# Six layer norms of a four-layer transformer tower computed with features on partitions

## The edit

Six of the eight norms (attention0, experts0, recurrent1, regrouped2, routed2, heads3) are done with features on partitions: `z` lies in four chunks of 408 columns (416 in experts0), each with the first half of the tokens on partitions 0 to 63 and the second half on partitions 64 to 127. The closing products have their operands exchanged, so that they write `z` in that form; their weights are centred ahead (`centred_weights`) or a product with a centring matrix is made. The variance is a product of the squares with a matrix of 1/64, which leaves it on all 64 partitions of a token; root, reciprocal and scaling run on chunks of 128 partitions by 408 columns, and the scaling writes `feat` (or `x_stacked`) itself. No tile is transposed. single_expert1, which needs the old activation by tokens, transposes `feat` on TensorE and copies it to `tok` on ScalarE. regrouped2 adds the old activation by a product with the identity, and its transposes of `mixed` become products with the identity. single_expert1 and experts3 keep their norms. `flat_norm` and the transposing parts of `centred_norm` go.

The core of the diff in the stages:

```diff
@@ attention0 @@
+            def close(g):
+                pe.wait_ge(mix_copied, g + 1)
+                c, r = g % 4, g // 4
+                cols, y = slice(g * GCOLS, (g + 1) * GCOLS), bank(2 + c)[D * r:D * r + D, 0:GCOLS]
+                nc.tensor.matmul(y, W["a0o"][:], mixT[:, cols], start=True, stop=False)
+                mm = nc.tensor.matmul(y, keep[:], feat[:, cols], start=False, stop=True)
+                if r:
+                    mm.then_inc(z_done, 1)
             scores(0)
             scores(1)
+            pe.wait_ge(weights_set, 1)
             for g in range(GROUPS):
                 turn_probs(g)
                 if g + 2 < GROUPS:
                     scores(g + 2)
                 mix(g)
-                if g >= 1:
-                    close(g)
-            close(GROUPS)
+                if g >= 1 and g != 4:
+                    close(g - 1)
+            pe.wait_ge(pT_copied, GROUPS)
+            close(3)
+            pe.wait_ge(s_read, GROUPS)
+            for c in range(3):
+                variance(pe, c)
+            close(GROUPS - 1)
+            variance(pe, 3)
...
@@ experts @@
+        if turn:
+            begin_norm, norm_vector, norm_scalar, variance = feature_norm(name + "n_", ctx, range(4), range(4, 8), centred,
+                                                                          COLS, HALF_T)
+        else:
+            begin_norm, norm_vector, norm_scalar, tok_done = centred_norm(name + "n_", ctx, z, centred, (1, 2))
...
-            for j in range(HT):
-                mm = nc.tensor.matmul(bank(0, 4)[:, j * P:(j + 1) * P], total[:, j * P:(j + 1) * P],
-                                      centre[:].rearrange("p r f -> p (r f)"), start=True, stop=True)
-                if j in (7, HT - 1):
-                    mm.then_inc(centred, 1)
-            norm_tensor(pe)
+            if turn:
+                def centre_of(c):
+                    nc.tensor.matmul(bank(c)[:, 0:COLS], centre[:].rearrange("p r f -> p (r f)"),
+                                     total[:, c * COLS:(c + 1) * COLS], start=True, stop=True).then_inc(centred, 1)
+                centre_of(0)
+                centre_of(1)
+                variance(pe, 0)
+                centre_of(2)
+                variance(pe, 1)
+                centre_of(3)
+                variance(pe, 2)
+                variance(pe, 3)
...
@@ recurrent1 @@
+                c, r = (groups - 1) % 4, (groups - 1) // 4
+                cols, y = slice((groups - 1) * GCOLS, groups * GCOLS), bank(4 + c)[D * r:D * r + D, 0:GCOLS]
+                nc.tensor.matmul(y, c_plus[:], x_re[:, cols], start=True, stop=False)
+                nc.tensor.matmul(y, c_minus[:], x_im[:, cols], start=False, stop=False)
+                mm = nc.tensor.matmul(y, keep[:], feat[:, cols], start=False, stop=True)
+                if r:
+                    mm.then_inc(z_done, 1)
...
             close(GROUPS - 1)
+            pe.wait_ge(bu_read, GROUPS)
+            for c in range(3):
+                variance(pe, c)
             close(GROUPS)
+            variance(pe, 3)
...
+            centred_weights(chain, sums, c_plus[:], c_minus[:], keep[:])
+            nc.vector.memset(spare[:], 0.0).then_inc(weights_set, 1)
...
@@ single_expert1 @@
+            pe.wait_ge(gelu_done, 2 * len(CHUNKS))
+            for t in range(TILES):
+                mm = nc.tensor.transpose(bank(0, 4)[:, t * D:(t + 1) * D], feat[0:D, t * P:(t + 1) * P], ident[0:D, 0:D])
+            mm.then_inc(old_done, 1)
...
+            act.wait_ge(old_done, 1)
+            nc.scalar.copy(tok[:].rearrange("p t f -> p (t f)"), bank(0, 4)[:, 0:TILES * D]).then_inc(tok_set, 1)
...
@@ regrouped2 @@
+            def centre_of(c):
+                pe.wait_ge(t_copied, 4 + c + 1)
+                for r in range(2):
+                    cols = slice(r * T // 2 + c * GCOLS, r * T // 2 + (c + 1) * GCOLS)
+                    mm = nc.tensor.matmul(bank(c)[D * r:D * r + D, 0:GCOLS], centre[:], feat[0:D, cols], start=True, stop=True)
+                mm.then_inc(z_done, 1)
             for g in range(GROUPS):
                 if g >= 2:
                     pe.wait_ge(t_copied, g - 1)
+                y = bank(4 + g % 2)[0:D]
+                nc.tensor.matmul(y[:, 0:GCOLS], ident[0:D, 0:D], feat[0:D, g * GCOLS:(g + 1) * GCOLS], start=True, stop=False)
                 for j in range(GROUP):
-                    mm = nc.tensor.transpose(bank(4 + g % 2)[0:D, j * S:(j + 1) * S], mixed[:, :, g * GROUP + j],
-                                             ident[0:S, 0:S])
+                    mm = nc.tensor.matmul(y[:, j * S:(j + 1) * S], mixed[:, :, g * GROUP + j], ident[0:S, 0:S],
+                                          start=False, stop=(j == GROUP - 1))
                 mm.then_inc(t_done, 1)
-            pe.wait_ge(t_copied, GROUPS)
-            turn_to_tokens(pe, z, mixT).then_inc(z_done, 1)
+                if g == 0:
+                    pe.wait_ge(centre_set, 1)
+                if g >= 5:
+                    centre_of(g - 5)
+            centre_of(3)
+            for c in range(4):
+                variance(pe, c)
...
@@ routed2 @@
-            for t in range(TILES):
-                cols = slice(t * P, (t + 1) * P)
-                nc.tensor.matmul(z[:, t], h2[:, cols], out_w[:], start=True, stop=False)
-                mm = nc.tensor.matmul(z[:, t], feat[:, cols], keep[:], start=False, stop=True)
-                if t in READY_AT:
-                    mm.then_inc(z_done, 1)
-            norm_tensor(pe)
+            def close(c):
+                for w, x in ((out_w, h2), (keep, feat)):
+                    for r in range(2):
+                        cols = slice(r * T // 2 + c * GCOLS, r * T // 2 + (c + 1) * GCOLS)
+                        mm = nc.tensor.matmul(bank(c)[D * r:D * r + D, 0:GCOLS], w[:], x[:, cols],
+                                              start=(w is out_w), stop=(w is keep))
+                mm.then_inc(z_done, 1)
+            close(0)
+            close(1)
+            variance(pe, 0)
+            close(2)
+            variance(pe, 1)
+            close(3)
+            variance(pe, 2)
+            variance(pe, 3)
...
@@ heads3 @@
-            for j in range(HT):
-                mm = nc.tensor.matmul(bank(0, 4)[:, j * P:(j + 1) * P], total[:, j * P:(j + 1) * P],
-                                      centre[:].rearrange("p r f -> p (r f)"), start=True, stop=True)
-                if j in (7, HT - 1):
-                    mm.then_inc(centred, 1)
-            norm_tensor(pe)
+            def centre_of(c):
+                nc.tensor.matmul(bank(c)[:, 0:GCOLS], centre[:].rearrange("p r f -> p (r f)"),
+                                 total[:, c * GCOLS:(c + 1) * GCOLS], start=True, stop=True).then_inc(centred, 1)
+            centre_of(0)
+            centre_of(1)
+            variance(pe, 0)
+            centre_of(2)
+            variance(pe, 1)
+            centre_of(3)
+            variance(pe, 2)
+            variance(pe, 3)
```

More of the change, by code:

```diff
@@ L546, in norm @@
         ctx.close()
-    def flat_norm(name, ctx, first_bank, z_ready):
+    def feature_norm(name, ctx, z_banks, var_banks, z_ready, cols, half, stack=None, space=None):
         mark = lambda n: sem(name + n, ctx)
[L551 to L555, removed]
-        eps, spare = sb(name + "eps", [P, 1], F32, ctx), sb(name + "spare1", [P, 1], F32, ctx)
[L557 to L562, removed]
@@ L564, in begin @@
         def begin(dve):
             nc.vector.memset(eps[:], LN_EPS).then_inc(eps_set, 1)
[L567 to L588, removed]
@@ L590, in on_scalar @@
-        def on_scalar(act):
[L591 to L597, removed]
+            nc.vector.memset(one_64th[:], 0.0).then_inc(mean_set, 1)
+            dve.wait_ge(mean_set, 1)
@@ L602, in on_scalar @@
             square(1)
-            root(0)
+            take_root(0)
             square(2)
[L605 to L617, removed]
@@ L648, in attention0 @@
         high, total = local("high", [S, 2, GROUP]), local("total", [S, 2, GROUP])
-        mixT = local("mixT", [D + 1, TP])
+        mixT = local("mixT", [D + 1, T])
+        keep, sums0, weights_set = local("keep0", [P, D]), local("sums0", [P, 2]), mark("weights_set")
         proj_done, proj_copied, v_done, v_copied, m_done = (mark(n) for n in ("proj_done", "proj_copied", "v_done", "v_copied", "m_done"))
@@ L654, in attention0 @@
         padded_clear = mark("padded_clear1")
-        z = psum[:, 2 * BANK:2 * BANK + TILES * D]
+        begin_norm, norm_vector, norm_scalar, variance = feature_norm("n0a_", ctx, range(2, 6), (0, 1, 6, 7), z_done, GCOLS, T // 2)
         block = ctx.enter_context(nc.Block())
@@ L757, in _ @@
                 nc.scalar.copy(mixT[0:D, g * GCOLS:(g + 1) * GCOLS], bank(6 + g % 2)[0:D, 0:GCOLS]).then_inc(mix_copied, 1)
+            norm_scalar(act)
         @block.gpsimd
@@ L781, in _ @@
             wait_weights(dve, "attn0")
+            begin_norm(dve)
```

(91 more changed lines are left out.)

34 lines of the change are left out of this document (13 added, 21 removed).

## The program it belongs to

```python
def _layernorm(x, axis=-1, eps=1e-05):
    m = jnp.mean(x, axis=axis, keepdims=True)
    v = jnp.var(x, axis=axis, keepdims=True)
    return (x - m) / jnp.sqrt(v + eps)
...
    h = _L0_tok_ref(x, ...)
    h = _layernorm(h + _L0_attn_ref(h, ...), axis=-1)   # attention0
    h = _layernorm(h + _L0_ffn_ref(h, ...), axis=-1)    # graph_gates, experts0
    h = _layernorm(h + _L1_attn_ref(h, ...), axis=-1)   # recurrent1
    h = _layernorm(h + _L1_ffn_ref(h, ...), axis=-1)    # single_expert1
    h = _layernorm(h + _L2_attn_ref(h, ...), axis=-1)   # regrouped2
    h = _layernorm(h + _L2_ffn_ref(h, ...), axis=-1)    # routed2
    h = _layernorm(h + _L3_attn_ref(h, ...), axis=-1)   # heads3
    h = _layernorm(h + _L3_ffn_ref(h, ...), axis=-1)    # experts3
    return h
```

## The kernel as it stood

| | |
|---|---|
| time, median of 3 runs | 1196.36 us (1191.72 to 1197.21) |
| profiled execution | 1190.95 us, span 1189.2 us |
| granted TensorE clock in it | 0.832 of full speed |
| TensorE matmul, busy | 897.6 us (75%) |
| VectorE, busy | 787.6 us (66%) |
| ScalarE, busy | 340.0 us (29%) |
| GpSimd, busy | 203.4 us (17%) |

### Its profile

How to read it: one execution, slowest core, us unless ns; L and a number is a source line. 1 busy time by engine, 2 the same in 40 slices (tenths; PEclk the granted TensorE clock), 3 DMA queues, 4 the chain that set the end, 5 groups by cost and what they waited for, 6 DMA issues and landing times. The chain is left out here.

```text
span 1189.2 us, 18369 instructions
## 1 busy us (share of the span) xinstructions
PE 897.6 (75%) x7177; PEld 641.6 (54%) x7177; DVE 787.6 (66%) x1532; ACT 340.0 (29%) x541; POOL 203.4 (17%) x193
## 2 busy tenths in 40 slices
PE   0998297954988894674666984557899899878996
PEld 0887257953877774233464533454588455533332
DVE  6898935245888886676983697954332688625556
ACT  3434032121111111421004102032421566564551
POOL 2000050005777770000000471000000000000000
PEclk9999597556999998787757897755895799977998
DMA  9860003001000110003102300000000000000001
GB/s 213 149 115 17 1 4 92 19 0 15 9 8 8 8 8 0 1 1 89 54 0 54 90 0 1 1 1 1 1 1 1 1 2 2 2 1 1 1 1 29
DMA packets 47539, 29.66 MB, mean 25 GB/s; under 512 B 22376, under 2 KB 46952, under 8 KB 47208
## 3 DMA queue, kind: packets, MB, share of 16 engines
q1 hardware_dynamic: 43368, 27.31, 10.4%
q0 software_dynamic: 4096, 1.32, 1.6%
HBM read 27.51 MB, written 1.10 MB: 24 GB/s over the span
## 5 line engine op out<-in xcount | busy, mean ns | idle before, releaser
L987 POOL DMA_INDIRECT got<-node_table,idx x128 | 128.8, 1006 | 37.4 <-issue 34.0
L1033 PE MATMUL psum<-placed,is_lo 128*128 128x260 f32 x512 | 120.6, 395 | 16.3 <-DVE placed L1115 16.3
L1033 PEld LDWEIGHTS psum<-placed,is_lo 128*128 128x128 f32 x512 | 99.0, 196 | 35.1 <-DVE placed L1115 19.8
L321 PE MATMUL psum<-hi_masks,lo_masks 128*128 128x128 fp8e4 x1024 | 60.1, 223 | 26.5 <-DVE hi_masks L405 26.5
L1115 DVE TENSOR_TENSOR placed<-is_hi,psum 128x2080 f32<-128x2080 f32 x32 | 72.8, 2317 | 2.5 <-DVE psum L1108 2.2
L321 PEld LDWEIGHTS psum<-hi_masks,lo_masks 128*128 128x128 fp8e4 x1024 | 59.4, 100 | 27.8 <-DVE hi_masks L405 26.9
L1380 ACT ACTIVATE e_hidden<-psum,w_f3b 128x832 f32<-128x832 f32 x64 | 58.1, 951 | 47.2 <-PE psum L1323 47.2
L309 PE MATMUL psum<-by_col,w_tok 64*64 64x204 f32 x800 | 38.3, 348 | 32.4 <-ACT by_col L360 30.8
L1323 PE MATMUL psum<-edge_src,padded 64*128 64x416 f32 x256 | 59.2, 581 | 3.7 <-DVE e_gates_turned L1432 2.0
L1337 PE MATMUL psum<-e_hidden,w_f3w 128*64 128x416 f32 x256 | 53.0, 536 | 0.0
L309 PEld LDWEIGHTS psum<-by_col,w_tok 64*64 64x64 f32 x800 | 32.5, 140 | 37.1 <-issue 32.8
(11 more groups left out here) (492 smaller groups left out, 1967.2 us busy)
## 6 DMA issues: line engine op xcount, KB each, us to landing
rows<-in_x SPq DMA_DIRECT2D x48, 224.0 KB, 6.7
w_mine<-in_L_ffn_routed SPq DMA_DIRECT2D x64, 129.0 KB, 2.0
got<-node_table,idx POOLq DMA_INDIRECT x128, 2.7
padded<-in_L_ffn_W SPq DMA_DIRECT2D x17, 64.0 KB, 2.2
e_dst<-in_L_ffn_edge_index SPq DMA_DIRECT2D x1, 1024.0 KB, 4.9
e_src<-in_L_ffn_edge_index SPq DMA_DIRECT2D x1, 1024.0 KB, 7.4
w_tok<-in_L_tok_weight SPq DMA_DIRECT2D x2, 400.0 KB, 9.0
w_f1wd<-in_L_ffn_Wd SPq DMA_DIRECT2D x2, 256.0 KB, 3.9
```

The costliest lines, as they stand in the source:

```text
L321: mm = nc.tensor.matmul(bank(4)[:, 0:P], lo[:, P * j:P * (j + 1)], hi[:, :, 8 * j:8 * j + 8], start=(c == 0 and j == 0), stop=(c == COUNTI ...
L987: nc.gpsimd.indirect_dma_start(got[q][:, j, :], None, table, bass.IndirectOffsetOnAxis(ap=idx[q][:, j:j + 1], axis=0)).then_inc(gathered[q ...
L1033: mm = nc.tensor.matmul(bank(4 + k)[:, 0:260], is_lo[q][:, j, :], placed[q % 2][:, j, k * HALF:(k + 1) * HALF, :].rearrange("p t f -> p (t ...
```

## A guess before measuring

The prediction took each stage's serial end, with the norm's chain and VectorE's widened reciprocals on the path, as the bound. Its per-stage gains and losses summed to +13 us, giving 1208 us, range 1193 to 1224.

## Timing with the edit

New time over old: 1.0303, so slower.

| | before | after |
|---|---|---|
| time, median | 1196.12 us | 1230.21 us |
| ratio to before, 95% interval | | 1.0303 (1.0261 to 1.0345) |
| span of the profiled execution | 1189.2 us | 1224.8 us |
| TensorE matmul, busy | 897.6 us | 885.9 us |
| VectorE, busy | 787.6 us | 844.6 us |

A forecast was written before the change was run, and what follows sets the result against it.

The forecast's parts named there:

- The reciprocals: In each changed norm, VectorE's reciprocal over 408 columns in place of a dozen: 2.7 us, four times per norm.
- VectorE's work per norm: Reciprocals plus two 64x408 multiplies per chunk at about 0.58 us: about 15.9 us per norm, 13.4 us in heads3.
- The sum of +13 us: Whole kernel: the stage-by-stage gains and losses together make it 13 us slower, predicted at 1208 us.
- experts0: This stage loses 26 short transposes and their copies but gains the reciprocals: +6 us.
- heads3: This stage loses 13 short transposes and their copies but gains the reciprocals: +6 us.
- routed2: Stage end: an estimated 30 us before; four longer products now close it and VectorE ends it at 24: -6 us.
- recurrent1: In this stage the norm's squares run beside the last group: -1.5 us.
- attention0: +1.5 us at the stage's end, -4 us from shorter closing products in its loop.
- regrouped2: Loses 3 us of turning to tokens and a block; gains eight residual products, centring and VectorE's 15.9 us: +11 us.
- The turn to tokens in the single expert: In single_expert1, the added turn to tokens hides behind the stage's gates.
- The forecast's strongest way to the other side: attention0's TensorE-bound loop gains 9 us, routed2 gains 10, residual products run at full clock: 1187 us; faster was given 0.15.

## Review

### Why the prediction was right in its direction and wrong in its size

The forecast was 1208 us, 1193 to 1224; measured were 1230.21 us, against 1196.12 us before. It is slower, as forecast, but outside the range.

The main cause: the loss sits in regrouped2, which grew by 27.3 us of the 36 us between the two traces. With that one stage put back the kernel took 1197.86 us, 0.6% over before. There the old activation is no longer added by VectorE to tokens but by TensorE, with a product with the identity, and the transposes became products that add to it; the turning of 64 tiles grew from 6.6 to 28.4 us. With the transposes kept and the old activation added by VectorE, the kernel took 1212.74 us, 1.7% over before in place of 3.0%. What ate the gain of the five other norms, whose transposes went away, are the reciprocals on spread variances: 24 of 2.7 us in all six, 65 us of VectorE. With them left out the kernel took 1169.38 us in one run, 1.9% under before.

Step by step:

- The reciprocals. The forecast worked out 2.7 us for 408 elements from two small ones; they took 2.70 us. Right. VectorE's work per norm, 15.9 us in the forecast, is 15.4 us by the forecast's own terms; the row of reciprocals and multiplies took 15.8 us with its gaps (858.39 to 874.19 us). The sum of +13 us on 1196.36 us gives 1209 us, not 1208.
- experts0 was forecast at +6 us and took +6.7, heads3 +6 and +6.8. Their ends, from the first centring product to the next stage, grew by 7.5 and 6.4 us. Right.
- routed2 was forecast at -6 us and took -5.6, recurrent1 -1.5 and -0.5. That these are near is luck, as two misses cancel in each. The ends gained more than was forecast: routed2, from its first closing product, took 21.1 us in place of 29.3 (the forecast had 24 in place of 30), and recurrent1, from its last group's values on, 16.7 in place of 19.6. Ahead of that both lost about 2.5 us, which the forecast did not have: in recurrent1 VectorE's set-up, with the constants and the centred weights, ended 2.4 us later, and in routed2 the first 14 instructions of TensorE took 8.88 us at a granted clock of 0.68 in place of 6.45 us at 1.00.
- attention0 was forecast at -2.5 us and took -8.1. The end of the stage, forecast at +1.5 us, hardly changed: from the last copy of the mixed values to the next stage 20.6 us before, 20.9 after. Its loop, forecast at -4 us, gained: that last copy started 73.3 us into the stage before and 64.9 after. The size of this gain is not shown by one trace: in six other kernels with the same loop the copy started between 62.4 and 70.2 us, the latest at a granted clock of 0.74 over the stage in place of 0.83.
- regrouped2 was forecast at +11 us and took +27.3. This is the step that failed. From the 26.3 us between the turning's start and the next stage the forecast took off 3 us and a block, and it added VectorE's 15.9 us, eight residual products and the centring; it gave the products no price of their own, and counted nothing for the transposes that became products. In the runs the norm behind the turning, with the reciprocals in it, took 21.2 us in place of 19.7, only 1.5 more. The turning took 21.8 us more. The residual products took 1.4 us each, 11 us in all. The 64 products that replaced 64 transposes took about 14 us at 128 instructions, where the transposes took 6.1 us at 64, both at a granted clock of 0.50. Two of the four centrings run between the groups and added 1.4 us each (a group takes 3.1 us without one and 4.5 us with one).
- The other 4.0 us of this stage lie at its start, which the forecast did not see: VectorE's first operation, on 64x64 elements, took 5.54 us beside GpSimd's memset of 5.53 us. Moved away from it, it took 0.175 us, and the stage was 3.5 us shorter. In the five traces with this start the turning began 82.5 to 86.6 us into the stage, in the three without it 78.5 to 79.7 us. The Trainium skill, on the page "SBUF — State Buffer", section "Who interferes with whom", says that VectorE in a two-port mode, which a tensor_scalar can take, and GpSimd lock each other out of a shared pair of ports for a whole instruction. The two durations fit this; no run shows the mode that the operation took.
- The turn to tokens in the single expert was forecast to hide; the stage took 6.2 us more. Its logits came 3.7 us later in the stage (at 28.4 us in place of 24.7) at a mean clock of 0.80 in place of 0.93: the first 12 instructions of TensorE took 7.37 us in place of 5.39, and the last 40 of the logits 7.89 in place of 6.15. VectorE, with the gates ready, then waited 1.43 us for the first product, which stands behind the added transposes, so the turn hid in part only; the last 1.0 us lies behind that. A fill of 40 transposes on the idle TensorE ahead of the stage raised the clock of its first stretch from 0.71 to 0.76 and left the ratio at 1.0304: the cause of the 3.7 us is not settled.

The first products of single_expert1 and of routed2, on TensorE's timelines before and then after. TensorE's idle time ahead of these stages grew from 2 us to 13 and 14 us, as the new norms leave it without work at their end.

```profile
639.26 5.39 PE L1643 MATMUL psum<-feat,padded 128*128 128x512 f32 x12 [1.83 <-PEq L2243]
...
842.95 6.45 PE L1913 MATMUL psum<-feat,padded 128*128 128x512 f32 x14 [1.60 <-PEq L2243]
```

```profile
637.96 7.37 PE L1643 MATMUL psum<-feat,padded 128*128 128x512 f32 x12 [12.79 <-PEq L2280]
...
875.11 8.88 PE L1935 MATMUL psum<-feat,padded 128*128 128x512 f32 x14 [13.89 <-PEq L2280]
```

The rows of VectorE's wait for the first product, on the timelines of VectorE and TensorE in single_expert1 after the change:

```profile
671.16 0.38 DVE L1701 TENSOR_TENSOR gates<-gates,score 128x208 f32<-128x208 f32 x1
672.96 0.69 DVE L1708 TENSOR_TENSOR weighed<-psum,gates 128x512 f32<-128x512 f32 x1 [1.43 <-PE psum L1660]
```

```profile
666.15 3.03 PE L1652 MATMUL psum<-ident,feat 64*128 64x64 f32 x26
669.11 5.46 PE L1660 MATMUL psum<-w_f1wd,hidden 128*128 128x512 f32 x8
```

The forecast's strongest way to the other side, 1187 us, needed the residual products at full clock. attention0 and routed2 did gain 13.7 us together, but the products ran at the half clock, and the loss in regrouped2 was about twice the gain of these two.

### What to carry to other kernels

A layout that removes transposes can spread a per-token number over all features: count the slow operation on it (here a reciprocal at 6.6 ns an element) by its new width before you count the transposes saved. When a transpose or a copy becomes an accumulating 32-bit product, price it at the clock that its own stretch is granted, and as two instructions where the transpose is one; an addition on an idle engine can be cheaper, as VectorE's was here (0.6 us a group, where the residual product took 1.4 us). When the new tail of a stage leaves TensorE idle, look at the first products of the next stage too: here two stages began 2.0 and 2.4 us slower. Constants made at the head of a stage belong away from a large memset of GpSimd.

### What the runs showed of the hardware that was not expected

- TensorE stayed at a granted clock of 0.50, the 1.2 GHz level, in the turning of regrouped2 through 28.44 busy us of 28.50, and through 31.20 of 31.20 us with the residual products widened from 64 to 128 rows. The Trainium skill, on the page "TensorE: Matmul & The Clock Gate", section "What's actually happening", says that sustained activity releases the throttle to 2.4 GHz. In these stretches the clock did not rise, and the measurement decides.
- At that clock 64 transposes of 51x51 32-bit values took 6.1 us, 95 ns each, and as products 16 instructions per group took 1.74 us, 218 ns for each product.
- A VectorE operation of 0.175 us took 5.54 us when it started with a GpSimd memset of 5.53 us.
- After a norm in which TensorE was idle for 12.8 us (single_expert1) and 13.9 us (routed2), where it had been idle for 1.8 and 1.6 us before, the stage's first products ran at a granted clock of 0.71 and 0.68 in place of 1.00. With 40 transposes in that idle time, which ended 3.1 us ahead of single_expert1, its clock was 0.76; what part the idle time has in this is not settled.
